# A macaron block: the mixer's time projection, mask copy and second normalisation are placed elsewhere

### What is the reference?

```python
x = x + 0.5 * ffn(layernorm(x))       # 64 experts, top 8, capacity 128
x = x + mixer(layernorm(x))
x = x + 0.5 * ffn(layernorm(x))

def mixer(x):
    xs, z = split(x @ W_in.T)                       # 1024 features each
    xc = silu(causal_conv(xs, taps=4) + conv_b)
    dt = (xc @ W_x.T)[..., :32]                     # time projection
    a  = softplus(dt @ W_dt.T + b_dt)
    return (xc * a * silu(z)) @ W_out.T
```

### What does the change do?

The time projection x_proj of chunk m-3 (before: m-4) follows chunk m on TensorE. The mask is turned behind chunk 0 (before: chunk 2), and VectorE copies it ahead of its convolutions (before: behind the third). The second normalisation runs on ScalarE behind the reads of chunk 2, as scale * x + shift, instead of on GpSimd; GpSimd makes the shift, -mean * rstd, for it.

```diff
+        shift2_made = sem("shift2_made")
@@ VectorE
+                if not early(s):
+                    keep_mask(s - 2, i - 1, b)
                 for m in range(MC):
                     if not over(s):
                         convolve(s * MC + m, m, b)
-                    if m == 2 and not early(s):
-                        keep_mask(s - 2, i - 1, b)
@@ ScalarE
+            def norm2(s, pb):
+                if not over(s):
+                    act.wait_ge(turned, s * KD + KD)
+                    act.wait_ge(res_made, s + 1)
+                act.wait_ge(shift2_made, s)
+                for j in range(GT):
+                    normal = act.activation(XN[:, j, :], X[pb][:, j, :], ACT.Identity,
+                                            bias=shift2[:, j:j + 1], scale=rstd2[:, j:j + 1])
+                normal.then_inc(xn2_made, 1)
...
-                        if 1 <= m < MC - 1:
-                            silu_xc(c - 1, m - 1)
+                    if not first(s) and m == 2:
+                        norm2(s, pb)
+                    if not over(s) and 1 <= m < MC - 1:
+                        silu_xc(c - 1, m - 1)
@@ GpSimd
                 if not first(s):
-                    if not over(s):
-                        pool.wait_ge(turned, s * KD + KD)
                     pool.wait_ge(var2_made, s)
                     rstd_of(pool, mv2, minus_half, rstd2).then_inc(rstd2_made, 1)
-                    pool.drain()
-                    for j in range(GT):
-                        normal = pool.tensor_scalar(XN[:, j, :], X[pb][:, j, :], neg_mean2[:, j:j + 1],
-                                                    rstd2[:, j:j + 1], ALU.add, ALU.mult)
-                    normal.then_inc(xn2_made, 1)
+                    pool.wait_ge(rstd2_made, s)
+                    pool.tensor_tensor(shift2[:, :], neg_mean2[:, :], rstd2[:, :], ALU.mult)\
+                        .then_inc(shift2_made, 1)
@@ TensorE
                         in_proj(m).then_inc(xs_done, 1)
-                        if m >= 4:
-                            x_proj(s, m - 4)
-                    if not early(s) and m == 2:
+                        if m >= 3:
+                            x_proj(s, m - 3)
+                    if not early(s) and m == 0:
...
                         in_proj(MC + m).then_inc(z_done, 1)
-                        if m < 4:
-                            x_proj(s, MC - 4 + m)
+                        if m < 3:
+                            x_proj(s, MC - 3 + m)
```

More of the change, by code:

```diff
@@ L906, in mixer @@
         mv, mv2 = (sb(f"mv{n}", [P, GT, 3], F32) for n in (1, 2))
-        neg_mean2 = sb("neg_mean2", [P, GT], F32)
+        neg_mean2, shift2 = (sb(n, [P, GT], F32) for n in ("neg_mean2", "shift2"))
         rstd, rstd2 = (sb(f"rstd{n}", [P, GT], F32) for n in (1, 2))
@@ L1210, in _ @@
                 high_xt(0, k)
+            def norm2(s, pb):
[7 more added lines that the diff above has]
+                normal.then_inc(xn2_made, 1)
             def body(s, i, b):
+                pb = before(i, b)[1]
                 for m in range(MC):
```

### What does the profiler show before the change?

One profiled execution on the slowest core, in us unless ns is written; L12 is line 12 of the kernel. 1 busy time (PEld: TensorE's weight loads), 2 busy tenths in 40 slices (PEclk: granted clock), 3 DMA queues, 4 the chain that ended last, 5 costly groups with the idle time before them and its releaser, 6 DMA issues. The chain is left out here.

```text
span 3025.9 us, 34774 instructions
## 1 busy us (share of the span) xinstructions
PE 2600.4 (86%) x10626; PEld 1839.6 (61%) x10626; DVE 1562.7 (52%) x3130; ACT 1063.6 (35%) x1914; POOL 1345.8 (44%) x1563
## 2 busy tenths in 40 slices
PE   8931999999949999999999999999996079999997
PEld 8930555555527777777777777777775045555554
DVE  6776122122227677777676777767674922212211
ACT  4530111111115555555564555555453011111111
POOL 1131444454425544455454555555453035444443
PEclk9655999999979999999999999999997589999999
DMA  6633999999930111100111110011101269999996
GB/s 212 212 134 143 305 331 336 307 337 331 332 85 1 42 44 43 44 30 16 43 43 43 42 43 21 25 43 43 44 29 40 118 200 334 337 316 330 331 320 177
DMA packets 125480, 469.47 MB, mean 155 GB/s; under 512 B 14704, under 2 KB 14960, under 8 KB 124656
## 3 DMA queue, kind: packets, MB, share of 16 engines
q1 hardware_dynamic: 82416, 359.45, 32.7%
q0 software_dynamic: 43008, 109.34, 13.8%
HBM read 380.53 MB, written 88.21 MB: 155 GB/s over the span
## 5 line engine op out<-in xcount | busy, mean ns | idle before, releaser
L1373 PE MATMUL c_chunk<-c_xt_hi,w_in_hi 128*128 128x512 f32 x1024 | 418.5, 409 | 6.8 <-ACT c_silu_z L1241 5.4
L1070 DVE SCALAR_TENSOR_TENSOR c_temp<-c_xs,c_taps,c_temp 128x512 f32<-128x512 f32 x384 | 357.1, 930 | 111.5 <-ACT c_temp L1229 91.8
L1374 PE MATMUL c_chunk<-c_xt_lo,w_in_hi 128*128 128x512 f32 x1024 | 408.3, 399 | 0.0
L1375 PE MATMUL c_chunk<-c_xt_hi,w_in_lo 128*128 128x512 f32 x1024 | 407.8, 398 | 0.0
L1310 POOL TENSOR_TENSOR c_half_lo<-c_gated,c_half_hi 128x512 fp32r<-128x512 f32 x128 | 174.2, 1366 | 305.9 <-ACT c_half_hi L1199 305.9
L1373 PEld LDWEIGHTS c_chunk<-c_xt_hi,w_in_hi 128*128 128x128 f32 x1024 | 195.6, 191 | 57.4 <-ACT c_silu_z L1241 12.4
L1341 POOL TENSOR_TENSOR c_gated<-c_gated,c_silu_z 128x512 f32<-128x512 f32 x128 | 168.1, 1326 | 137.4 <-ACT c_silu_z L1241 137.4
L1375 PEld LDWEIGHTS c_chunk<-c_xt_hi,w_in_lo 128*128 128x128 f32 x1024 | 194.5, 190 | 47.8
L1374 PEld LDWEIGHTS c_chunk<-c_xt_lo,w_in_hi 128*128 128x128 f32 x1024 | 195.0, 190 | 42.8
L1379 PE MATMUL c_turn<-ident,c_xn 128*128 128x128 f32 x512 | 86.5, 295 | 141.7 <-ACT c_x2t L1189 58.8
L1357 POOL TENSOR_TENSOR c_half_lo<-c_gated,c_half_hi 128x512 fp32r<-128x512 f32 x128 | 169.5, 1324 | 84.2 <-ACT c_half_hi L1207 84.2
(11 more groups left out here) (218 smaller groups left out, 5154.7 us busy)
## 6 DMA issues: line engine op xcount, KB each, us to landing
ma_w<-moe_w SPq DMA_DIRECT2D x192, 768.0 KB, 7.4
mb_w<-moe_w SPq DMA_DIRECT2D x192, 768.0 KB, 7.4
r_x<-x SPq DMA_DIRECT2D x16, 1024.0 KB, 6.3
x<-r_x SPq DMA_DIRECT2D x16, 1024.0 KB, 7.0
c_x<-x SPq DMA_DIRECT2D x16, 1024.0 KB, 5.6
x<-c_x POOLq DMA_DIRECT2D x16, 1024.0 KB, 4.8
out<-c_x POOLq DMA_DIRECT2D x16, 1024.0 KB, 4.8
w_stage<-w_in SPq DMA_DIRECT2D x4, 1024.0 KB, 4.8
```

The source lines that it names most:

```text
L1070: conv = dve.scalar_tensor_tensor(out=t, in0=xs[m % 2][:, tap:tap + GW], scalar=taps[:, m, tap:tap + 1], in1=t, op0=ALU.mult, op1=ALU.add)
L1373: pe.matmul(bank, a[0], b[0], start=start, stop=False)
L1374: pe.matmul(bank, a[0], b[1], start=False, stop=False)
L1375: return pe.matmul(bank, a[1], b[0], start=False, stop=stop)
```

### How fast was the old version?

| what | value |
|---|---|
| median of 3 runs | 3014.93 us (3011.87 to 3019.85) |
| the profiled execution, its time / its span | 3027.59 us / 3025.9 us |
| TensorE busy | 2600.4 us, 86% |
| VectorE busy | 1562.7 us, 52% |
| GpSimd busy | 1345.8 us, 44% |
| ScalarE busy | 1063.6 us, 35% |
| granted TensorE clock, mean | 0.93 |
| one mixer step, 1420.5 to 1506.0 us | TensorE busy 78.9 of 85.5 us, clock 0.98 |

### What was predicted before the run?

The prediction took the mixer loop to be bound by TensorE; cutting x2t and mask waits saves 93 us, half_lo(1) costs 18, net 75, taken as 72: 2943 us, range 2922 to 2967.

### Faster or slower?

The kernel now needs 2.8% less time.

| | kernel before | with the change |
|---|---|---|
| median of 4 runs each | 3017.39 us (3011.87 to 3030.05) | 2935.47 us (2928.51 to 2944.36) |
| ratio | 1 | 0.9724, 95% interval 0.9683 to 0.9766 |
| profiled execution, time / span | 3027.59 / 3025.9 us | 2944.36 / 2942.7 us |
| a mixer step | 88.0 us, some 89.5 us | 83.3 us |
| mixer, step 1's x2 addition to step 16's | 1327.5 us | 1246.4 us |

What follows compares the result with a forecast made beforehand.

Steps and rivals of the forecast that it cites:

- the two causes that the forecast named: In the mixer loop, TensorE's waits for ScalarE's x2t copies, 53.1 us, and VectorE's mask copy, 33.2 us, between 1000 and 2200 us.
- its term in the sum: At the mixer's later transposes, a lag of three cuts TensorE's x2t waits: 53.1 x 15/14 over the loop, 57 us.
- 36 - 18 = 18 us: In the mixer loop, 36 us saved by the early mask copy, less 18 us for ScalarE's normalisation delaying half_lo(1).
- The mask copy's place: At the mixer's first transpose, copying the mask ahead of the convolutions removes a 2.55 us wait: 33.2 x 14/13, 36 us.
- The normalisation on ScalarE: In the mixer, four normalisations on ScalarE make TensorE wait some 1.2 us for half_lo(1), 15 times: 18 us back.
- of what GpSimd loses none was to be on the path: In each mixer step GpSimd loses 4.58 us of work, none of it on the path.
- no new wait comes in the later chunks: In the mixer's later chunks ScalarE has about 3.0 us of work against TensorE's 3.8, so no new wait.
- ScalarE as the pacer: Rival in the mixer: TensorE waits 1 us at eight chunks, saves 6.2; steps 1.8 us longer, 3042 us; slower 0.03.

### Why the prediction came out near, and which step of it was wrong

Forecast: 2943 us (2922 to 2967), 72 us less. Measured: 2935.47 against 3017.39 us, 82 us less. The main cause is the shorter lag of the time projection, the larger of the two causes that the forecast named: with a lag of four ScalarE's write of half_hi waits for a time projection that TensorE issues a chunk later, and the copy of x2t stands behind it in ScalarE's queue; with a lag of three that projection is already issued. The lag alone took the kernel to 2952.75 us (ratio 0.979, interval 0.9749 to 0.983), 62 us; its term in the sum was 57. That the two figures lie so near is in part chance: between 1000 and 2200 us the lag alone took 47 us of waits for x2t away and also the 33 us for the mask, and brought 27 us of waits for half_lo(0), which stood in no term.

The sum was near for a wrong reason: two of its terms were wrong and offset each other, and one was missing. For the mask and the normalisation together it had 36 - 18 = 18 us; the whole change is 17 us under the kernel with the lag alone (2935.47 against 2952.75, not timed side by side). Neither 36 nor -18 is right, and that they met is luck:

- The mask copy's place was to cost 2.55 us a step, 36 us in all. This is the step that failed. With the mask moved early and nothing else the kernel took 3021.35 us against 3020.46 for the kernel before, timed beside it, ratio 1.0002: the second transpose then waited 3.46 us instead of 1.21, for an x2t copy behind a silu that waited for VectorE's convolution of chunk 3. And with the mask put back late in the full change it took 2926.41 us, steps of 82.8 us against 83.3. The wait came from a slow chain on VectorE, not from a bad place in its queue: with the second normalisation moved to ScalarE and the mask left late the wait is gone. That chain, convolution by convolution, leads on to the next transpose's x2t, so a copy ahead of it lets TensorE reach the next wait sooner and no more.
- The normalisation on ScalarE was to cost 18 us, and of what GpSimd loses none was to be on the path. This step failed too. The new wait is there (0.85 us at the projection of chunk 1, where 1.2 were forecast, and 0.64 us at the second transpose), but the move as a whole is a gain: alone it took the kernel to 2979.89 us (ratio 0.987, interval 0.9827 to 0.9914), and on top of the lag, mask late, it took 2926.41 us where the lag alone took 2952.75 (ratios to the kernel before 0.9693 and 0.979). GpSimd was on the path twice. Its normalisation held its subtractions for half_lo(0) and half_lo(1) back until both ran beside VectorE's convolution of chunk 2, which took 4.39 us; with the normalisation on ScalarE that convolution ran alone, in 2.41 us. And half_lo(0), which a lag of three wants early, stood behind the 4.6 us of normalisation (with lag and early mask but GpSimd's normalisation, TensorE waited 1.8 to 1.9 us for it in most steps, 2.3 in two). The Trainium skill, SBUF — State Buffer, section "SBUF: two separate sides", has the rule behind the first: a VectorE operation with two inputs in SBUF and a GpSimd operation that reads SBUF take one shared pair of ports in turn, and the other blocks. The convolution reads two such inputs, and the traces agree in kind: its three instructions take 2.41 us alone, 3.29 us beside one GpSimd subtraction and 4.39 us beside two, the subtraction goes from 1.27 to 1.65 us beside them, and neither runs free.
- The clock was not in the sum. Before, the granted clock fell to half (1.2 of 2.4 GHz) for 3.4 us in 7 of 15 steps, in six of them behind the mask wait, and each of these six was 1.5 us longer (89.5 against 88.0); after, it stayed at full speed throughout the loop. That is 10 of the 82 us: the waits alone came to 71 us where 72 were forecast, and the clock is what the forecast fell short by.
- That no new wait comes in the later chunks held: transposes two and three are 3.77 us apart with no wait between them, and 5.13 before.
- What could have turned it the other way, ScalarE as the pacer with 1 us at each of eight chunks, did not come, though its four normalisations took 2.93 us where 2.4 were estimated: its busy share rose only from 35% to 38%, and of TensorE's waits two small ones a step go back to it, 0.85 (by way of half_lo) and 0.64 us.

Waits of 4.7 us a step (88.0 to 83.3) over 15 steps, 71 us, and 10 us of clock make the 81 us that the loop lost. The best set of parts is the lag of three and the normalisation on ScalarE without the early mask, 2926.41 us; that it beats the whole change is read from the steps of the two traces, as the ratios' intervals overlap.

### What carries over to other kernels?

A wait in a trace is not a price. Before counting it as a gain ask what the waiting engine meets next: if the next wait hangs on the same queue (here VectorE's convolutions), the first one may only move, and the price is the difference in when that chain ends. A lag between producer and consumer through double buffers is one of the first things to look at where waits of equal length recur chunk after chunk (1.21 us, three a step). And when work leaves an engine that the bottleneck does not wait for, look at what that work pushed back on its queue, and at what runs longer beside it.

### What did the runs show of the hardware?

In these eight kernels the falls of TensorE's clock go with one long wait, not with the sum of waits. With early mask, ScalarE's normalisation and a lag of four TensorE waited about 4.7 us a step (0.85, 1.45, 1.21 and 1.21 us), and the clock never fell in the loop. With early mask and lag it waited only 2.4 us a step (26.0 + 7.4 us over 14 steps), but 1.8 to 1.9 us of it at once, and the clock fell 6 times behind such a wait; with the early mask alone, 3.4 to 3.7 us at once, it fell in every step. The long wait is not all there is to it: before, 14 steps had the same 2.55 us wait and 6 of them a fall, and with early mask and lag the two longest waits, 2.3 us, had none. What decides between such steps is not shown. The stretch behind the wait in the kernel with the early mask alone:

```profile
1438.40:1442.40 4.00, 3.39 (x11) 2.87 (x12) 3.82 (x5) 2.41 (x6) 2.35 (x2) 0.57 0.84 320
```

The Trainium skill, TensorE: Matmul & The Clock Gate, section "What's actually happening", says that a monitor sets the clock by how busy TensorE has lately been; these rows agree in so far as every fall in a loop came at the end of a wait of 1.8 us or more, or within 1.4 us behind it. A fall does not always cost its full 1.5 us: in the kernel with the lag alone steps with and without one took 84.6 to 84.7 us. The trace shows where it went: in five of the six steps without a fall TensorE waited another 1.15 us for x2t (the 5.7 us of its row), and in the nine steps with one it did not.
